# A cross-attention kernel: keys and scores in pieces of 512 and 384 columns instead of twice 448

## The chip, the cores and the metric

The kernel runs on one core of a Trainium2 chip. The metric is the time of one execution on the device in microseconds (us), as the median of several runs. A profile records one execution, instruction by instruction, for the engines TensorE (PE; its weight loads are PEld), VectorE (DVE), ScalarE (ACT), GpSimd (POOL) and the queue of SyncE (SP). The engines run side by side and wait for each other through semaphores.

## What is computed

64 tokens of width 512 pass through one layer: cross-attention to 6272 context rows (32 query heads, 8 key/value heads of width 128, rotary positions), then a small sparse mixing layer, then a stage with a Sinkhorn normalisation of 4 x 4 matrices. Nearly all of the time is cross-attention:

```python
q = (query @ wq).reshape(bs, sq, HQ, DK).transpose(0, 2, 1, 3)
k = (key @ wk).reshape(bs, sk, HKV, DK)
v = (value @ wv).reshape(bs, sk, HKV, DV)
...
q = apply_rope(q, pos)
k = apply_rope(k, curr_seq_pos + jnp.arange(sk))
scores = jnp.einsum('bhqd,bhkd->bhqk', q, k) / scale
attn = jax.nn.softmax(scores + m[:, None, :, :], axis=-1)
out = jnp.einsum('bhqk,bhkd->bhqd', attn, v)
```

## The kernel before

The context lies in 7 blocks (NB) of 896 columns (BK, seven tiles of 128). Within a block the 8 key/value heads are taken in 4 units of two heads, so there are 28 units, numbered u. Four query heads share a key/value head: 256 query columns (QC), in two halves i of 128.

Every large product is a split one. Each operand is kept as a high part of type float32r and the rest, the low part; `split_matmul` (lines 492 to 496) issues three matmuls: high x high, high x low, low x high. In the profile these are lines 494, 495 and 496, whatever the product is; the names of the tiles tell them apart.

A head's keys are made in two pieces of 448 columns (HB). A unit has four pieces i = 0 to 3: pieces 0 and 1 are the first head's two halves, 2 and 3 the second head's. A piece takes this way: TensorE projects it into p_kv[i] (`pe_project_k`, 12 matmuls of 448 columns); VectorE multiplies it with the cosines and sines into rc and rs (`k_rope`, three operations); GpSimd adds rc and rs (`rotate`, line 988); ScalarE copies the sum's high part to kt_hi (`act_k_hi`); GpSimd subtracts it, which leaves kt_lo (line 993). k_lo_ready counts the pieces that are done. Each of rc and rs has two places, so piece i waits until piece i - 2 is done with its own. Values take a similar way with 256-column matmuls, through the same p_kv banks (`pe_project_v`).

Scores (`pe_scores`) of one head and one half of its queries are two groups of three matmuls of 448 columns, one per key piece, into two banks of p_s. They wait for both pieces of the head, once. VectorE then adds the mask and takes the running extremum over all 896 columns (`mask_scores`, line 1136), ScalarE takes the exponential, ScalarE and VectorE write it as two float16 planes, DMAs turn the planes, ScalarE widens them to pt_hi and pt_lo (line 778), and TensorE multiplies them with the values (`pe_pv`, output p_o).

The order on each engine is written out by hand in slots, one for each head (s = 0 and 1 in a unit). On TensorE a slot (`pe_slot`) is: two small transposes that spread the rescaling factors (p_f, line 562); scores i = 0; a fill; scores i = 1; then outputs of the head before in two parts (12 and 9 matmuls) among further fills. In slot s = 0 the fills are this unit's four value pieces, in slot s = 1 the next unit's four key pieces: piece 0 between the two sets of scores, piece 1 after the second. So in slot s = 1 the sequence is transposes, scores, piece 0, scores, piece 1, outputs, piece 2, outputs, piece 3, and then the next unit's slot s = 0 starts with transposes and the scores that need pieces 0 and 1. On the other engines the steps of softmax and of keys and values follow each other in an equally fixed order. In the first block the projections of the queries and the splitting of the weights lie among these steps; the first scores also wait for q_lo_ready, whose work (`rotate_q`, tile qt_lo) stands on GpSimd behind pieces 0, 1 and 2. After the last block the output projection (lines 688 and 689, 512 columns) and the small layers follow.

Of the kernel before, what the change touches and what calls it, by code (L numbers as in the profile page):

```python
# [28 lines left out]
NB = KEYS // BK  # L29
HB = BK // 2  # L30
UNITS = HKV // 2
# [16 lines left out]
SPREAD_FLOOR = 80.0  # L48
assert NB * BK == KEYS and UNITS == 4


# [39 lines left out]
def perceiver(nc, A):  # L91
    with ExitStack() as ctx:
# [30 lines left out]

        R_ROPE = region(4 * (3 * BK + 4 * HB))
        R_ACC = region(4 * HKV * QC)
# [31 lines left out]
        def both(name, shape, where):  # L157
# [12 lines left out]
                         for early, wv, ct, kt, rope, wk in zip(wo_early, wo_wv, wo_ct, wo_kt, wo_rope, wo_wk))  # L170
# [15 lines left out]
                                   for k, name in enumerate(("mask_sb", "cos_sb", "sin_sb")))  # L186
        rc = place("rc", [P, 2, HB], F32, R_ROPE + 4 * 3 * BK)
        rs = place("rs", [P, 2, HB], F32, R_ROPE + 4 * (3 * BK + 2 * HB))
        rq = sb("rq", [P, QC])
# [308 lines left out]
        def pe_project_k(pe, b, g, i):  # L498

            u = UNITS * b + g  # L500
            head, half = 2 * g + i // 2, i % 2
            need(pe, v_lo_ready, 4 * (u - 1) + i + 1)
            if i < 2 and g == 0:
                tiles = KT * b + (i + 1) * KT // 2 + 1 - i
                pe.wait_ge(ctx_hi_ready, tiles)
                pe.wait_ge(ctx_lo_ready, tiles)
            if i == 0 and isinstance(b, int) and b == 0:
                pe.wait_ge(w_lo_ready, 2 * g + 1)
            cols = slice(half * HB, (half + 1) * HB)
            for c in range(DC):  # L510
                w = slice(head * DH, (head + 1) * DH)
                last = split_matmul(p_kv[i][:, 0:HB], wk_hi[:, c, w], wk_lo[:, c, w],
                                    ct_hi[:, c, cols], ct_lo[:, c, cols], c == 0, c == DC - 1)
            last.then_inc(k_projected, 1)
# [28 lines left out]
        def pe_scores(pe, b, g, s, i):  # L543

            u = UNITS * b + g
            h = 2 * u + s
            if i == 0:
                pe.wait_ge(k_lo_ready, 4 * u + 2 * s + 2)
                if isinstance(b, int) and b == 0:
                    pe.wait_ge(q_lo_ready, 2 * g + s + 1)  # L550
            need(pe, scores_masked, 2 * h + i)
            q = slice((2 * g + s) * QC + i * P, (2 * g + s) * QC + (i + 1) * P)
            for f in range(2):
                k = slice(f * HB, (f + 1) * HB)
                last = split_matmul(p_s[:, f, 0:HB], qt_hi[:, q], qt_lo[:, q], kt_hi[:, s, k], kt_lo[:, s, k], True, True)
            last.then_inc(scores_ready, 1)
# [207 lines left out]
        def act_k_hi(act, b, g, i):  # L764
            u = UNITS * b + g
            act.wait_ge(k_rotated, 4 * u + i + 1)
            f = i % 2
            nc.scalar.activation(kt_hi[:, i // 2, f * HB:(f + 1) * HB], rc[:, i % 2, 0:HB], ACT.Copy).then_inc(k_hi_ready, 1)  # L768

# [193 lines left out]
        def _(pool):  # L963
# [20 lines left out]
            def rotate(b, g, i):  # L984

                u = UNITS * b + g
                pool.wait_ge(k_products, 4 * u + i + 1)
                nc.gpsimd.tensor_tensor(rc[:, i % 2, 0:HB], rc[:, i % 2, 0:HB], rs[:, i % 2, 0:HB], ALU.add  # L988
                                        ).then_inc(k_rotated, 1)
                pool.wait_ge(k_rotated, 4 * u + i + 1)  # L990
                pool.wait_ge(k_hi_ready, 4 * u + i + 1)
                f = slice((i % 2) * HB, (i % 2 + 1) * HB)
                nc.gpsimd.tensor_tensor(kt_lo[:, i // 2, f], rc[:, i % 2, 0:HB], kt_hi[:, i // 2, f].bitcast(F32),  # L993
                                        ALU.subtract).then_inc(k_lo_ready, 1)
# [51 lines left out]
        def _(dve):  # L1046
# [46 lines left out]
            def k_rope(b, g, i):  # L1093

                u = UNITS * b + g
                dve.wait_ge(k_projected, 4 * u + i + 1)
                need(dve, k_lo_ready, 4 * u + i - 1)
                if i == 0 and g == 0:
                    dve.wait_ge(rope_loaded, 32 * (b + 1))
                f = slice((i % 2) * HB, (i % 2 + 1) * HB)  # L1100
                src = p_kv[i]
                nc.vector.tensor_tensor(rc[:, i % 2, 0:HB], src[:, 0:HB], cos_sb[:, f], ALU.mult)
                nc.vector.tensor_tensor(rs[0:HALF, i % 2, 0:HB], src[HALF:P, 0:HB], sin_sb[HALF:P, f], ALU.mult)
                nc.vector.tensor_tensor(rs[HALF:P, i % 2, 0:HB], src[0:HALF, 0:HB], sin_sb[0:HALF, f], ALU.mult)\  # L1104
                    .then_inc(k_products, 1)
# [18 lines left out]
            def mask_scores(b, g, s, i):  # L1124
# [6 lines left out]
                if i == 0:  # L1131
                    if g == 0 and s == 0:
                        dve.wait_ge(mask_loaded, 32 * (b + 1))
                    need(dve, scores_masked, 2 * h)
                need(dve, planes_ready, 2 * (h - 1) + i + 1)
                nc.vector.tensor_tensor_reduce(out=scores[:, i, :].rearrange("p (f n) -> p f n", f=2),  # L1136
                                               in0=p_s[:, :, 0:HB], in1=mask_sb[:, :].rearrange("p (f n) -> p f n", f=2),
                                               scale=-1.0, scalar=n_run[:, (b + 1) % 2, c], op0=ALU.add, op1=ALU.min,
# [363 lines left out]
```

## Time and profile before

| | |
|---|---|
| median of 3 runs | 1011.82 us (1011.64 to 1012.42) |
| the profiled execution | 1011.42 us, of which its span (first to last instruction) is 1009.6 us |
| PE busy | 932.3 us (92%), 6119 matmuls |
| PEld busy | 876.9 us (87%) |
| DVE busy | 755.1 us (75%) |
| ACT busy | 616.5 us (61%) |
| POOL busy | 324.2 us (32%) |
| TensorE clock granted, mean | 0.964 of full speed |

Busy is the time in which at least one instruction of an engine runs. Matmuls are pipelined: the recorded time of one goes beyond the start of the next, so a busy PE is not yet a PE at its peak, and the cost of a matmul in a stream is the time from its start to the start of the next. The mean clock is below 1 because of the last 80 us, where TensorE has little to do.

### The profile page before, as it was taken

What the parts mean: (1) busy time and instruction counts of PE and PEld (TensorE: products, weight loads), DVE (VectorE), ACT (ScalarE), POOL (GpSimd) and SP (SyncE); (2) the same over time, 40 slices, a digit from 0 to 9 for tenths busy, and PEclk for the clock granted to TensorE, in tenths of its full rate; (3) what the DMA queues carried; (4) which work ended last, traced back from release to release, by engine and by line L of the source; (5) the groups of instructions that cost most, each with busy time, mean ns of one, the idle gap of its engine ahead of it and who ended that gap; (6) DMA issues with size and microseconds to landing.
All of it is one profiled execution on the core that took longest, in us unless ns stands there. A gap on an engine that the chain in (4) does not pass through costs nothing.

```text
span 1009.6 us, 16960 instructions
## 1 busy us (share of the span) xinstructions
PE 932.3 (92%) x6119; PEld 876.9 (87%) x6119; DVE 755.1 (75%) x1463; ACT 616.5 (61%) x1002; POOL 324.2 (32%) x259
## 2 busy tenths in 40 slices
PE   5999999999999999999999999999999999998400
PEld 4999999999999999999999999999999999967300
DVE  6566668767897768877787777867878767866787
ACT  3375657676676677666686666766667667764200
POOL 3563553223443223442223432233432235500000
PEclk9999999999999999999999999999999999999655
DMA  9658565434536435445435433545435454492000
GB/s 277 143 121 175 118 152 87 95 88 75 107 70 105 93 54 105 86 90 100 70 79 112 85 85 67 111 82 109 74 64 112 106 125 107 64 285 73 1 0 6
DMA packets 256868, 99.88 MB, mean 99 GB/s; under 512 B 210448, under 2 KB 248208, under 8 KB 256784
## 3 DMA queue, kind: packets, MB, share of 16 engines
q1 hardware_dynamic: 256784, 98.79, 47.0%
q8 instruction: 49, 0.80, 0.3%
q14 instruction: 35, 0.29, 0.1%
HBM read 47.24 MB, written 0.13 MB: 47 GB/s over the span
## 4 chain that ended last, share of the span: by engine, by line
PE 85%; DVE 8%; POOL 2%; issue 2%; ACT 2%; DMA 1%; SPq 0%; DVEq 0%; POOLq 0%; ACTq 0%
PE p_kv L494 17%; PE p_kv L496 17%; PE p_kv L495 17%; PE p_s L494 5%; PE p_o L496 4%; PE p_o L494 4%; PE p_o L495 4%; PE p_s L496 4%; PE p_s L495 4%; DVE sx L1365 2%; PE p_f L538 2%; DVE sq L1370 2%; DVE sq L1371 1%; PE p_kv L641 1%; PE p_f L562 1%
## 5 line engine op out<-in xcount | busy, mean ns | idle before, releaser
L988 POOL TENSOR_TENSOR rc<-rc,rs 128x448 f32<-128x448 f32 x112 | 131.7, 1176 | 366.3 <-DVE rs L1104 366.1
L495 PE MATMUL p_kv<-wv_lo,ct_hi 128*128 128x256 f32 x784 | 221.8, 283 | 0.0
L494 PE MATMUL p_kv<-wv_hi,ct_hi 128*128 128x256 f32 x784 | 221.8, 283 | 0.0
L496 PE MATMUL p_kv<-wv_hi,ct_lo 128*128 128x256 f32 x784 | 221.8, 283 | 0.0
L993 POOL TENSOR_TENSOR kt_lo<-rc,kt_hi 128x448 fp32r<-128x448 f32 x112 | 152.9, 1366 | 152.8 <-ACT kt_hi L768 152.8
L1120 DVE SCALAR_TENSOR_TENSOR planes<-scores,planes 128x896 f16<-128x896 f32 x112 | 127.6, 1139 | 91.2 <-ACT planes L794 90.3
L494 PE MATMUL p_kv<-ct_hi,wk_hi 128*128 128x448 f32 x448 | 165.4, 369 | 5.4 <-DVE ct_lo L1073 5.3
L496 PE MATMUL p_kv<-ct_hi,wk_lo 128*128 128x448 f32 x448 | 164.8, 368 | 0.0
L495 PE MATMUL p_kv<-ct_lo,wk_hi 128*128 128x448 f32 x448 | 164.6, 368 | 0.0
L1136 DVE CUSTOM_DVE_ANT_0 scores<-p_s,mask_sb,n_run 128x896 f32<-128x896 f32 x112 | 128.7, 1149 | 45.9 <-PE p_s L496 44.6
L494 PEld LDWEIGHTS p_kv<-wv_hi,ct_hi 128*128 128x128 f32 x784 | 150.4, 192 | 0.5
L495 PEld LDWEIGHTS p_kv<-wv_lo,ct_hi 128*128 128x128 f32 x784 | 150.4, 192 | 0.5
L496 PEld LDWEIGHTS p_kv<-wv_hi,ct_lo 128*128 128x128 f32 x784 | 150.4, 192 | 0.0
L768 ACT ACTIVATE kt_hi<-rc 128x448 fp32r<-128x448 f32 x112 | 64.4, 575 | 123.8 <-POOL rc L988 123.8
L787 ACT ACTIVATE scores<-scores,n_run 128x896 f32<-128x896 f32 x112 | 115.5, 1031 | 0.0
L761 ACT ACTIVATE v_hi<-p_kv 128x512 fp32r<-128x512 f32 x112 | 60.2, 537 | 89.9 <-PE p_kv L496 67.5
L494 PE MATMUL p_o<-pt_hi,v_hi 128*128 128x256 f32 x392 | 111.4, 284 | 0.0
L496 PE MATMUL p_o<-pt_hi,v_lo 128*128 128x256 f32 x392 | 110.9, 283 | 0.0
L495 PE MATMUL p_o<-pt_lo,v_hi 128*128 128x256 f32 x392 | 110.8, 283 | 0.0
L794 ACT ACTIVATE planes<-scores 128x896 f16<-128x896 f32 x112 | 106.6, 952 | 3.5
L778 ACT ACTIVATE pt_hi<-turned 128x896 fp32r<-128x896 f16 x112 | 105.6, 943 | 1.3 <-DMA turned<-planes 1.3
L778 ACT ACTIVATE pt_lo<-turned 128x896 fp32r<-128x896 f16 x112 | 105.3, 941 | 0.0
(180 smaller groups left out, 1756.5 us busy)
## 6 DMA issues: line engine op xcount, KB each, us to landing
ctx_raw<-in_ctxT SPq DMA_DIRECT2D x49, 256.0 KB, 3.7
stage<-in_wq SPq DMA_DIRECT2D x16, 512.0 KB, 6.3
turned<-planes SPq DMA_TRANSPOSE x224, 3.0
cos_sb<-in_cosT SPq DMA_DIRECT2D x7, 448.0 KB, 3.7
sin_sb<-in_sinT SPq DMA_DIRECT2D x7, 448.0 KB, 5.3
mask_sb<-in_mask SPq DMA_DIRECT2D x14, 224.0 KB, 3.6
stage<-in_wk SPq DMA_DIRECT2D x4, 512.0 KB, 4.0
stage<-in_wv SPq DMA_DIRECT2D x4, 512.0 KB, 4.2
```

The source lines that it names most:

```text
L494: nc.tensor.matmul(out, w_hi, x_hi, start=start, stop=False)
L495: nc.tensor.matmul(out, w_hi, x_lo, start=False, stop=False)
L496: return nc.tensor.matmul(out, w_lo, x_hi, start=False, stop=stop)
L761: nc.scalar.activation(v_hi[:, 2 * i:2 * i + len(v_tiles(i)), :].rearrange("p t n -> p (t n)"), p_kv[i][:, 0:n], ACT.Copy).then_inc(v_hi_r ...
L768: nc.scalar.activation(kt_hi[:, i // 2, f * HB:(f + 1) * HB], rc[:, i % 2, 0:HB], ACT.Copy).then_inc(k_hi_ready, 1)
L778: nc.scalar.activation(dst[:, :, q], turned[:, i, plane, :, :], ACT.Copy, scale=1.0 / LIFT).then_inc(ready, 1)
L787: nc.scalar.activation(scores[:, i, :], scores[:, i, :], ACT.Exp, bias=n_run[:, b % 2, c], scale=-1.0, accum_out=rsum[:, c]).then_inc(prob ...
L794: nc.scalar.activation(planes[:, i, 0, :], scores[:, i, :], ACT.Copy, scale=LIFT).then_inc(plane_hi_ready, 1)
L988: nc.gpsimd.tensor_tensor(rc[:, i % 2, 0:HB], rc[:, i % 2, 0:HB], rs[:, i % 2, 0:HB], ALU.add).then_inc(k_rotated, 1)
L993: nc.gpsimd.tensor_tensor(kt_lo[:, i // 2, f], rc[:, i % 2, 0:HB], kt_hi[:, i // 2, f].bitcast(F32), ALU.subtract).then_inc(k_lo_ready, 1)
L1120: nc.vector.scalar_tensor_tensor(out=planes[:, i, 1, :], in0=scores[:, i, :], scalar=LIFT, in1=planes[:, i, 0, :], op0=ALU.mult, op1=ALU.s ...
L1136: nc.vector.tensor_tensor_reduce(out=scores[:, i, :].rearrange("p (f n) -> p f n", f=2), in0=p_s[:, :, 0:HB], in1=mask_sb[:, :].rearrange( ...
```

## The change

The two pieces of a head's keys get 512 and 384 columns. The same cuts hold for the projection, the rotation (its two buffers rc and rs become one row of 896 columns each, of the same total size), the split and the scores. The first group of scores waits for the first piece alone, the second for the second piece. The masking pass reads the scores' two banks as one run of 896 columns, since the first piece now fills the 512 columns of its bank.

```diff
-HB = BK // 2
+KEY_AT = (0, 4 * P, BK)
...
+def key_piece(i):
+    return slice(KEY_AT[i % 2], KEY_AT[i % 2 + 1])
...
-        R_ROPE = region(4 * (3 * BK + 4 * HB))
+        R_ROPE = region(4 * (3 * BK + 2 * BK))
...
-        rc = place("rc", [P, 2, HB], F32, R_ROPE + 4 * 3 * BK)
-        rs = place("rs", [P, 2, HB], F32, R_ROPE + 4 * (3 * BK + 2 * HB))
+        rc = place("rc", [P, BK], F32, R_ROPE + 4 * 3 * BK)
+        rs = place("rs", [P, BK], F32, R_ROPE + 4 * 4 * BK)
...
-            cols = slice(half * HB, (half + 1) * HB)
+            cols = key_piece(i)
...
-                last = split_matmul(p_kv[i][:, 0:HB], wk_hi[:, c, w], wk_lo[:, c, w],
+                last = split_matmul(p_kv[i][:, 0:cols.stop - cols.start], wk_hi[:, c, w], wk_lo[:, c, w],
...
             if i == 0:
-                pe.wait_ge(k_lo_ready, 4 * u + 2 * s + 2)
                 if isinstance(b, int) and b == 0:
                     pe.wait_ge(q_lo_ready, 2 * g + s + 1)
...
             for f in range(2):
-                k = slice(f * HB, (f + 1) * HB)
-                last = split_matmul(p_s[:, f, 0:HB], qt_hi[:, q], qt_lo[:, q], kt_hi[:, s, k], kt_lo[:, s, k], True, True)
+                if i == 0:
+                    pe.wait_ge(k_lo_ready, 4 * u + 2 * s + f + 1)
+                k = key_piece(f)
+                last = split_matmul(p_s[:, f, 0:k.stop - k.start], qt_hi[:, q], qt_lo[:, q], kt_hi[:, s, k], kt_lo[:, s, k], True, True)
...
-            nc.scalar.activation(kt_hi[:, i // 2, f * HB:(f + 1) * HB], rc[:, i % 2, 0:HB], ACT.Copy).then_inc(k_hi_ready, 1)
+            nc.scalar.activation(kt_hi[:, i // 2, f], rc[:, f], ACT.Copy).then_inc(k_hi_ready, 1)
...
-                nc.gpsimd.tensor_tensor(rc[:, i % 2, 0:HB], rc[:, i % 2, 0:HB], rs[:, i % 2, 0:HB], ALU.add
+                nc.gpsimd.tensor_tensor(rc[:, f], rc[:, f], rs[:, f], ALU.add
...
-                nc.gpsimd.tensor_tensor(kt_lo[:, i // 2, f], rc[:, i % 2, 0:HB], kt_hi[:, i // 2, f].bitcast(F32),
+                nc.gpsimd.tensor_tensor(kt_lo[:, i // 2, f], rc[:, f], kt_hi[:, i // 2, f].bitcast(F32),
...
-                nc.vector.tensor_tensor(rc[:, i % 2, 0:HB], src[:, 0:HB], cos_sb[:, f], ALU.mult)
+                nc.vector.tensor_tensor(rc[:, f], src[:, 0:n], cos_sb[:, f], ALU.mult)
...
-                nc.vector.tensor_tensor_reduce(out=scores[:, i, :].rearrange("p (f n) -> p f n", f=2),
-                                               in0=p_s[:, :, 0:HB], in1=mask_sb[:, :].rearrange("p (f n) -> p f n", f=2),
+                nc.vector.tensor_tensor_reduce(out=scores[:, i, :],
+                                               in0=p_s[:, :, :].rearrange("p f n -> p (f n)")[:, 0:BK], in1=mask_sb[:, :],
```

The number of matmuls, of the other operations and of the DMAs, and their order, stay as they are.

## Rows read from the trace of the kernel before

**Rows 1.** The page: busy time of each engine, and the chain that ended last.
```profile
PE 932.3 (92%) x6119; PEld 876.9 (87%) x6119; DVE 755.1 (75%) x1463; ACT 616.5 (61%) x1002; POOL 324.2 (32%) x259
...
PE 85%; DVE 8%; POOL 2%; issue 2%; ACT 2%; DMA 1%; SPq 0%; DVEq 0%; POOLq 0%; ACTq 0%
```

**Rows 2.** Groups by form, TensorE: line, operation, tiles, shape, count, busy us, mean ns.
```profile
L494 PE MATMUL p_kv<-ct_hi,wk_hi 128*128 128x448 f32 x448 | 165.4, 369 | 5.4 <-DVE ct_lo L1073 5.3
...
L494 PE MATMUL p_s<-kt_hi,qt_hi 128*128 128x448 f32 x224 | 88.4, 395 | 1.4 <-POOL qt_lo L981 0.8 <-POOL kt_lo L993 0.3 <-DVE n_run L1136 0.3
```

**Rows 3.** Timeline, TensorE, 256 and 512 columns: start us, us, line, operation, tiles.
```profile
119.76 0.28 PE L494 MATMUL p_kv<-wv_hi,ct_hi 128*128 128x256 f32 x1
...
122.88 0.28 PE L496 MATMUL p_kv<-wv_hi,ct_lo 128*128 128x256 f32 x1
...
907.74 0.39 PE L689 MATMUL p_kv<-wo_early_lo,acc 128*128 128x512 f32 x1
...
909.36 0.39 PE L688 MATMUL p_kv<-wo_hi_wv,acc 128*128 128x512 f32 x1
...
912.53 0.39 PE L688 MATMUL p_kv<-wo_hi_ct,acc 128*128 128x512 f32 x1
```

**Rows 4.** Timeline, TensorE: 448 columns in slot s = 1 of one unit.
```profile
523.67 0.37 PE L494 MATMUL p_kv<-ct_hi,wk_hi 128*128 128x448 f32 x1
...
527.39 0.37 PE L494 MATMUL p_kv<-ct_hi,wk_hi 128*128 128x448 f32 x1
...
531.30 0.37 PE L494 MATMUL p_kv<-ct_hi,wk_hi 128*128 128x448 f32 x1
...
533.53 0.36 PE L496 MATMUL p_kv<-ct_hi,wk_lo 128*128 128x448 f32 x1
```

**Rows 5.** Timeline, TensorE: transposes and scores at the start of that slot.
```profile
522.22 0.38 PE L562 MATMUL p_f<-ident,fac 128*128 128x128 f32 x2
522.36 0.45 PE L494 MATMUL p_s<-kt_hi,qt_hi 128*128 128x448 f32 x1
...
526.15 0.37 PE L494 MATMUL p_s<-kt_hi,qt_hi 128*128 128x448 f32 x1
```

**Rows 6.** Timeline, TensorE: starts of scores, at the first block's border and in mid-kernel.
```profile
161.21 0.47 PE L494 MATMUL p_s<-kt_hi,qt_hi 128*128 128x448 f32 x1 [0.29 <-DVE n_run L1136]
...
507.10 0.47 PE L494 MATMUL p_s<-kt_hi,qt_hi 128*128 128x448 f32 x1
...
537.25 0.38 PE L562 MATMUL p_f<-ident,fac 128*128 128x128 f32 x2
537.46 0.47 PE L494 MATMUL p_s<-kt_hi,qt_hi 128*128 128x448 f32 x1
```

**Rows 7.** Timeline, GpSimd: the subtractions of pieces 0 and 1 in that unit.
```profile
532.39 2.00 POOL L993 TENSOR_TENSOR kt_lo<-rc,kt_hi 128x448 fp32r<-128x448 f32 x1 [2.90 <-ACT kt_hi L768]
...
536.25 1.16 POOL L993 TENSOR_TENSOR kt_lo<-rc,kt_hi 128x448 fp32r<-128x448 f32 x1 [0.75 <-ACT kt_hi L768]
```

**Rows 8.** Timeline, VectorE: two sums of one column beside the longer subtraction.
```profile
533.29 2.23 DVE L1148 SCALAR_TENSOR_TENSOR l_run<-l_run,fac,rsum 128x1 f32<-128x1 f32 x2
```

**Rows 9.** Timeline, ScalarE: the last widening of probabilities ahead of the outputs.
```profile
539.91 0.94 ACT L778 ACTIVATE pt_lo<-turned 128x896 fp32r<-128x896 f16 x1
```

**Rows 10.** Groups by form: a product, the masking pass, a copy; idle before, releaser last.
```profile
L1102 DVE TENSOR_TENSOR rc<-p_kv,cos_sb 128x448 f32<-128x448 f32 x112 | 69.2, 618 | 24.3 <-PE p_kv L496 24.2
...
L1136 DVE CUSTOM_DVE_ANT_0 scores<-p_s,mask_sb,n_run 128x896 f32<-128x896 f32 x112 | 128.7, 1149 | 45.9 <-PE p_s L496 44.6 <-issue 0.3
...
L768 ACT ACTIVATE kt_hi<-rc 128x448 fp32r<-128x448 f32 x112 | 64.4, 575 | 123.8 <-POOL rc L988 123.8
```

**Rows 11.** Timeline, TensorE: the kernel's start, first key piece and first scores.
```profile
12.78 0.57 PE L495 MATMUL p_kv<-ct_lo,wk_hi 128*128 128x448 f32 x1
...
15.02 0.57 PE L495 MATMUL p_kv<-ct_lo,wk_hi 128*128 128x448 f32 x1
...
32.02 0.44 PE L494 MATMUL p_s<-kt_hi,qt_hi 128*128 128x448 f32 x1 [0.78 <-POOL qt_lo L981]
```

More of the change, by code:

```diff
@@ L500, in pe_project_k @@
             u = UNITS * b + g
-            head, half = 2 * g + i // 2, i % 2
+            head = 2 * g + i // 2
             need(pe, v_lo_ready, 4 * (u - 1) + i + 1)
@@ L766, in act_k_hi @@
             act.wait_ge(k_rotated, 4 * u + i + 1)
-            f = i % 2
-            nc.scalar.activation(kt_hi[:, i // 2, f * HB:(f + 1) * HB], rc[:, i % 2, 0:HB], ACT.Copy).then_inc(k_hi_ready, 1)
+            f = key_piece(i)
+            nc.scalar.activation(kt_hi[:, i // 2, f], rc[:, f], ACT.Copy).then_inc(k_hi_ready, 1)
         def act_pt(act, h, i):
@@ L987, in rotate @@
                 pool.wait_ge(k_products, 4 * u + i + 1)
-                nc.gpsimd.tensor_tensor(rc[:, i % 2, 0:HB], rc[:, i % 2, 0:HB], rs[:, i % 2, 0:HB], ALU.add
+                f = key_piece(i)
+                nc.gpsimd.tensor_tensor(rc[:, f], rc[:, f], rs[:, f], ALU.add
                                         ).then_inc(k_rotated, 1)
@@ L991, in rotate @@
                 pool.wait_ge(k_hi_ready, 4 * u + i + 1)
-                f = slice((i % 2) * HB, (i % 2 + 1) * HB)
-                nc.gpsimd.tensor_tensor(kt_lo[:, i // 2, f], rc[:, i % 2, 0:HB], kt_hi[:, i // 2, f].bitcast(F32),
+                nc.gpsimd.tensor_tensor(kt_lo[:, i // 2, f], rc[:, f], kt_hi[:, i // 2, f].bitcast(F32),
                                         ALU.subtract).then_inc(k_lo_ready, 1)
@@ L1099, in k_rope @@
                     dve.wait_ge(rope_loaded, 32 * (b + 1))
-                f = slice((i % 2) * HB, (i % 2 + 1) * HB)
+                f = key_piece(i)
+                n = f.stop - f.start
                 src = p_kv[i]
-                nc.vector.tensor_tensor(rc[:, i % 2, 0:HB], src[:, 0:HB], cos_sb[:, f], ALU.mult)
-                nc.vector.tensor_tensor(rs[0:HALF, i % 2, 0:HB], src[HALF:P, 0:HB], sin_sb[HALF:P, f], ALU.mult)
-                nc.vector.tensor_tensor(rs[HALF:P, i % 2, 0:HB], src[0:HALF, 0:HB], sin_sb[0:HALF, f], ALU.mult)\
+                nc.vector.tensor_tensor(rc[:, f], src[:, 0:n], cos_sb[:, f], ALU.mult)
+                nc.vector.tensor_tensor(rs[0:HALF, f], src[HALF:P, 0:n], sin_sb[HALF:P, f], ALU.mult)
+                nc.vector.tensor_tensor(rs[HALF:P, f], src[0:HALF, 0:n], sin_sb[0:HALF, f], ALU.mult)\
                     .then_inc(k_products, 1)
```

## The prediction

> **What bounds the kernel now.** The page comes first. TensorE is busy 932.3 of 1009.6 us, VectorE 75%, and the chain that ended last lies 85% on TensorE [rows 1]. So for nearly the whole span the kernel costs what TensorE's stream costs. A matmul's recorded duration (369 ns for 448 columns [rows 2]) overlaps the next one's, so what counts is the step from one start to the next, and that is read from TensorE's timeline.
>
> **Steps by width.** 256 columns: from 119.76 to 122.88 us lie 26 steps, 120.0 ns each. 512 columns in the same mode, in the output projection: 14 steps from 909.36 to 912.53 us, 226.4 ns; the seven before them, from 907.74 us, are dearer, 231.4 ns [rows 3]. 448 columns come in two moods. Behind a run of 256-column value matmuls 18 steps from 523.67 to 527.39 us cost 206.7 ns; elsewhere, 11 steps from 531.30 to 533.53 us cost 202.7 ns [rows 4]. A straight line through 256 and 512 rises 0.416 ns a column, which is the 2.4 GHz level, on a base of 13.6 ns, and gives 199.8 ns for 448. The 448-column matmul stands 2.9 to 6.9 ns above it. That excess is what the change can take away.
>
> **How much of the stream has this width.** Keys 3 x 448, scores 3 x 224 [rows 2]: 2016 matmuls, that become 1008 of 512 and 1008 of 384. I take one unit (two heads of one block, 28 in the kernel), from the scores at 507.10 us to those at 537.46 us: 30.36 us [rows 6]. Of its four key projections two are in each mood, and of its four sets of scores about half the steps. The mean of a 448 is (206.7 + 202.7) / 2 = 204.7 ns. The two sets that follow the small transposes hold one longer first step (522.36 to 523.67 us, 1.31 us for six, where six plain ones cost 1.24) [rows 4, 5]; that stays.
>
> **The widths after.** 512: 226.4 to 231.4 ns, both measured; I take 227.2, nearest to the longer stretch. 384: no row has it in this mode. Lower end 173.2 ns (the line); upper end 178.1 ns (the line and the mean excess of a 448, 4.9 ns). I take 173.2: the two widths that the trace shows on one base are whole multiples of 128, as 384 is, and 448 is not. That is the weakest step here; two points fix a line whatever lies between. A pair then costs 400.4 ns against 2 x 204.7 = 409.4, so 9.0 less; 1008 pairs give **-9.1 us**.
>
> The Trainium skill speaks against this: "TensorE: Matmul & The Clock Gate", section "Back-to-back issue gap", has the warm gap as N / 2.4 plus 2.5 ns, a straight line in N, by which two pieces of 448 cost what a 512 and a 384 cost. This trace agrees on the slope and not at 448, which stands 16 to 20 ns over N / 2.4 where 256 and 512 stand 13; by the rule the sum would be that of the second rival.
>
> **The wait.** The scores of a unit's first head wait for both key pieces of that head. The second is ready at 536.25 + 1.16 = 537.41 us [rows 7] and the first score matmul starts at 537.46 us. The transposes ahead of it start at 537.25, 0.21 us before [rows 6]; at the unit's other head the same transposes stand only 0.14 us before their scores [rows 5]. So TensorE stands still for 0.07 us, though the profile books nothing for it. 24 units repeat it; 0.07 x 24 = **-1.7 us** if it goes. It is small, but were it left in, faster matmuls would bring nothing: the loop key projection, VectorE, ScalarE, GpSimd, scores has no slack.
>
> What is late next is the second half of those scores, which still waits for the second piece. I measure from the end of key piece 0 on TensorE (526.15 us) [rows 5]. Before, the second piece is ready 11.26 us later. After, with the operations' own time in proportion to their columns (64 in 448, which is the upper end, as each has a fixed part): three rotation products, 3 x 0.09 = +0.26; ScalarE's copy +0.08 for piece 0 and -0.08 for piece 1; GpSimd's subtraction of piece 0 between +0.17 (of 1.16 us) and +0.29 (of its 2.00 us), taken as +0.20; addition and subtraction of piece 1, -0.17 each [rows 7, 10]. Net +0.12: ready at 11.38, matmul 0.05 later, at 11.43 us. TensorE itself gets there after scores 1.20, piece 1 2.08, outputs 12 x 0.12 = 1.44, piece 2 2.73, outputs 1.08, piece 3 2.08, transposes 0.14 and half the scores 0.76: 11.51 us. The wait is hidden, by 0.08 us; with the upper price of the subtraction it lacks 0.01. I book nothing and keep 0 to 0.1 us a unit (0 to 2.4 us) for the range. Behind this waiting matmul stands all of TensorE, and VectorE's masking of these scores.
>
> **The other engines.** Products, copies and GpSimd's operations keep their number and total columns, so their busy time stays. The masking pass reads its 896 columns as one run instead of two: taken as nothing, bounded by one step of its kind, +-0.05 us of 1.15, and VectorE stood idle 45.9 us ahead of this line [rows 10]. Piece 2, of 512 columns, is rotated some 0.5 us later, and ScalarE turns the probabilities behind its copy; it ends them at 540.85 us [rows 9], and the output matmuls that need them start at 537.46 + 1.32 (scores) + 24 x 0.12 (values) + 1.22 (scores) = 542.88 us. 2.0 us of cover, of which 0.5 and TensorE's own gain are used; uncovered it would cost its 0.5 us a unit. No DMA is moved, nor is a queue passed.
>
> **The start.** Here nothing hides the longer first piece. The first scores start at 32.02 us, held by qt_lo, which stands on GpSimd behind pieces 0, 1 and 2: 1408 columns instead of 1344. TensorE begins at its 1.2 GHz level (six steps from 12.78 to 15.02 us, 373 ns each) [rows 11] and is at the upper one when piece 0 ends, so its 12 x 64 more columns come at 0.44 ns, +0.34 us. Products +0.26, GpSimd's two operations net +0.33, copy +0.08: **+1.0 us**. TensorE is full from there, so it carries to the end.
>
> **The sum.** -9.1 - 1.7 + 1.0 = -9.8 us. At the border of the first block TensorE waits once for VectorE's masking (161.21 us) [rows 6], which doesn't get faster: one unit's gain, 0.4 us, is given back. -9.4 from the profiled execution's 1011.4 us (span 1009.6, 1.8 around it) is 1002.0; the median of the runs stands 0.4 higher, so **1002.4 us**.
>
> **Rivals.** *384 is dear too.* It carries 448's excess: 1008 x 4.9 ns = +4.9 us, **1007.3**. For it: nothing shows 384, and two widths on a line say little. *A straight line after all*, or both widths at their upper ends: 231.4 + 178.1 = 409.5 ns a pair, as before. Only the wait and the start remain: **1011.1**, no change. For it: 512 did cost 231.4 in a stretch where other engines worked. Against: 256 keeps 120.0 ns in the middle of the kernel. *GpSimd becomes the bound: slower.* The subtraction of piece 0 takes 2.00 us instead of 1.16, while VectorE's two tiny l_run operations stretch to 2.23 us [rows 7, 8]; the two engines hold each other up. If the moved times bring the second piece's addition or subtraction into that too, it ends 0.84 us later against a slack of 0.08: 0.76 x 24 = +18.2 us on 1002.4, **1020.6**. It decides from 0.08 + 9.4 / 24 = 0.5 us a unit. Against: the second subtraction already runs beside VectorE's products and takes 1.16 us. That the change doesn't do what it says can be left out: widths and waits are plain in the diff.
>
> **Chances.** Forecast 0.60, 384 dear 0.20, straight line 0.11, GpSimd 0.09. The range 998.5 to 1009.0 takes in the first two: below, 512 at 226.4 ns (0.8 us) and a 384 a little under the line; above, what may remain of the wait. About 0.2% (2 us) is what a measurement of this kernel can tell from no change: faster 0.81, same 0.11, slower 0.08.
>
> **What would show it.** In the trace of after: steps of 173 ns for 384 and 227 for 512 columns; a unit of 29.95 instead of 30.36 us; transposes 0.14 us before each set of scores that follows them; the first scores at 33.0 us; one 2-us operation of GpSimd in a unit and no more. A step of 178 ns, or a pause between the halves of the scores, would make the number wrong.

## The result, and the profile after

The changed kernel takes 1007.81 us in the median of 6 runs (1006.05 to 1009.3), the kernel before 1011.85 us (6 runs, 1011.64 to 1012.58). The ratio is 0.9963, with a 95% interval of 0.9953 to 0.9973: faster, by 4.0 us where 9.4 were forecast. The gain of the widths came to about half of its forecast, and three small losses were not in the sum. The profiled execution took 1007.07 us, with a span of 1005.3.

The page of the changed kernel, as [rows 1]:

```profile
PE 926.4 (92%) x6119; PEld 862.9 (86%) x6119; DVE 753.3 (75%) x1463; ACT 613.4 (61%) x1002; POOL 328.0 (33%) x259
...
PE 86%; DVE 7%; POOL 2%; issue 2%; ACT 1%; DMA 1%; SPq 0%; DVEq 0%; POOLq 0%; ACTq 0%
```

TensorE is still the bound, with 5.9 us less to do. The starts on its timeline give the steps. This is one clean unit in the middle of the changed kernel, slot s = 1, where [rows 4, 5] stood before (start us, us, line, operation, tiles):

```profile
250.09 0.38 PE L569 MATMUL p_f<-ident,fac 128*128 128x128 f32 x2
250.23 0.48 PE L500 MATMUL p_s<-kt_hi,qt_hi 128*128 128x512 f32 x1
...
251.55 0.39 PE L500 MATMUL p_kv<-ct_hi,wk_hi 128*128 128x512 f32 x1
...
254.31 0.39 PE L500 MATMUL p_s<-kt_hi,qt_hi 128*128 128x512 f32 x1
...
256.57 0.33 PE L500 MATMUL p_kv<-ct_hi,wk_hi 128*128 128x384 f32 x1
...
257.44 0.33 PE L502 MATMUL p_kv<-ct_hi,wk_lo 128*128 128x384 f32 x1
...
264.95 0.38 PE L569 MATMUL p_f<-ident,fac 128*128 128x128 f32 x2
265.09 0.47 PE L500 MATMUL p_s<-kt_hi,qt_hi 128*128 128x512 f32 x1
```

Three readings. From 256.57 to 257.44 us lie five steps of 384 columns, 174 ns each. Piece 0 (251.55 to 254.31 us) costs 230.0 ns a step instead of 227.2. And the transposes now stand 0.14 us ahead of the scores that follow them (264.95 and 265.09), where 0.21 us lay between them in [rows 6]: the wait is gone.

GpSimd in the same unit, against [rows 7]:

```profile
260.80 2.01 POOL L1000 TENSOR_TENSOR kt_lo<-rc,kt_hi 128x512 fp32r<-128x512 f32 x1 [2.82 <-ACT kt_hi L775]
...
264.48 1.01 POOL L1000 TENSOR_TENSOR kt_lo<-rc,kt_hi 128x384 fp32r<-128x384 f32 x1 [0.70 <-ACT kt_hi L775]
```

The second piece is done at 264.48 + 1.01 = 265.49 us. Its first use, the 384-column scores, comes 0.77 us behind 265.09, at 265.86 us. One operation of 2 us is left, as before.

At the start and in the last block stand two lines that have no partner before. TensorE's timeline of the changed kernel, and ScalarE's:

```profile
27.53 3.68 PE L544 MATMUL p_f<-xnT,stage 128*128 128x64 f32 x32
33.09 0.68 PE L500 MATMUL p_s<-kt_hi,qt_hi 128*128 128x512 f32 x1 [1.88 <-POOL qt_lo L988]
33.57 0.63 PE L501 MATMUL p_s<-kt_lo,qt_hi 128*128 128x512 f32 x1
34.00 0.63 PE L502 MATMUL p_s<-kt_hi,qt_lo 128*128 128x512 f32 x1
34.43 0.52 PE L500 MATMUL p_s<-kt_hi,qt_hi 128*128 128x384 f32 x1
34.75 0.52 PE L501 MATMUL p_s<-kt_lo,qt_hi 128*128 128x384 f32 x1
...
69.39 0.47 PE L500 MATMUL p_s<-kt_hi,qt_hi 128*128 128x512 f32 x1
...
843.11 0.34 PE L502 MATMUL p_s<-kt_hi,qt_lo 128*128 128x384 f32 x1
844.21 0.35 PE L500 MATMUL p_o<-pt_hi,v_hi 128*128 128x256 f32 x1 [0.76 <-issue]
```

```profile
840.53 1.90 ACT L813 ACTIVATE wo_hi_wv<-wo_early 128x2048 fp32r<-128x2048 f32 x1
...
843.17 0.93 ACT L785 ACTIVATE pt_lo<-turned 128x896 fp32r<-128x896 f16 x1
```

The idle time ahead of the first scores grew from 0.78 us [rows 11] to 1.88, and the steps behind them are 0.43 us for 512 columns (33.57 to 34.00) and 0.32 us for 384 (34.43 to 34.75), nearly twice those in mid-kernel. In the last block TensorE stops for 1.10 - 0.17 = 0.93 us for the probabilities: the outputs wait for both parts of them, and ScalarE ends the second, pt_lo, at 843.17 + 0.93 = 844.10 us.

The view of stretches gives the granted clock (columns: stretch, its length, busy time of PE, PEld, DVE, ACT, POOL with counts, granted clock, DMA share, GB/s). First the kernel before, then the changed one:

```profile
33.30:36.60 3.30, 3.30 (x30) 3.29 (x28) 1.16 (x2) 1.27 (x3) 2.28 (x3) 1.00 0.00 0
930.40:933.80 3.40, 3.40 (x13) 2.17 (x13) 0.42 (x1) 0.00 (x0) 0.00 (x0) 0.50 0.00 0
```

```profile
33.30:36.60 3.30, 3.30 (x12) 3.01 (x12) 1.98 (x4) 0.70 (x2) 2.39 (x3) 0.50 0.00 0
930.40:933.80 3.40, 2.03 (x10) 1.02 (x8) 1.68 (x5) 1.28 (x3) 0.00 (x0) 1.00 0.00 0
```

Behind the longer pause the changed kernel's clock stands at 1.2 GHz from 33.3 to 36.6 us, 12 matmuls where before 30 ran. In the small layers it is the other way: this execution of before fell to 1.2 GHz for 3.4 us, and this execution of the changed kernel did not. That second difference is not the change's. Of the ten profiles in this document that end as the kernel before does, four have this fall and six do not; from the start of the last unit to the end the four take 138.1 to 138.3 us, the six 136.3 to 136.8.

The span, cut at the starts of the scores that open the units (us, before and after):

| stretch | before | after | difference |
|---|---|---|---|
| start to first scores | 32.02 | 33.09 | +1.08 |
| first unit | 34.87 | 36.29 | +1.42 |
| units 1 and 2 | 74.82 | 74.55 | -0.28 |
| unit 3, to the border of the first block | 31.37 | 30.61 | -0.77 |
| units 4 to 25 | 668.07 | 663.35 | -4.72 |
| unit 26, in the last block | 30.37 | 31.10 | +0.73 |
| last unit and all that follows | 138.11 | 136.30 | -1.81 |
| span | 1009.63 | 1005.28 | -4.35 |

A clean unit falls from 30.364 to 30.10 us, -0.26. The unit that crosses a block's border, one in four, falls by only about 0.1.

### The profile page after: what moved, and what is told of

It reads as the page before. It is cut to its first block, busy times and chain, and to the rows that moved or that the text cites. A ratio compares the mean times of both kernels' runs of the same rounds, so it can differ in the third digit from the quotient of the medians.

```text
span 1005.3 us, 16960 instructions
## 1 busy us (share of the span) xinstructions
PE 926.4 (92%) x6119; PEld 862.9 (86%) x6119; DVE 753.3 (75%) x1463; ACT 613.4 (61%) x1002; POOL 328.0 (33%) x259
## 4 chain that ended last, share of the span: by engine, by line
PE 86%; DVE 7%; POOL 2%; issue 2%; ACT 1%; DMA 1%; SPq 0%; DVEq 0%; POOLq 0%; ACTq 0%
PE p_kv L500 18%; PE p_kv L501 18%; PE p_kv L502 18%; PE p_s L500 5%; PE p_o L502 5%; PE p_o L501 4%; PE p_o L500 4%; PE p_s L502 4%; PE p_s L501 4%; DVE sx L1373 2%; PE p_f L544 2%; DVE sq L1378 2%; DVE sq L1379 1%; PE p_kv L648 1%; PE p_f L569 1%
## 5 line engine op out<-in xcount | busy, mean ns | idle before, releaser
L996 POOL TENSOR_TENSOR rc<-rc,rs 128x512 f32<-128x512 f32 x112 | 128.8, 1150 | 337.8 <-DVE rs L1112 337.8
L1000 POOL TENSOR_TENSOR kt_lo<-rc,kt_hi 128x512 fp32r<-128x512 f32 x112 | 159.4, 1423 | 174.9 <-ACT kt_hi L775 174.9
L500 PE MATMUL p_kv<-ct_hi,wk_hi 128*128 128x512 f32 x448 | 163.7, 365 | 5.5 <-DVE ct_lo L1080 5.5
L501 PE MATMUL p_kv<-ct_lo,wk_hi 128*128 128x512 f32 x448 | 163.7, 365 | 0.0
L502 PE MATMUL p_kv<-ct_hi,wk_lo 128*128 128x512 f32 x448 | 163.4, 365 | 0.0
L775 ACT ACTIVATE kt_hi<-rc 128x512 fp32r<-128x512 f32 x112 | 64.0, 571 | 126.6 <-POOL rc L996 126.6
L500 PEld LDWEIGHTS p_kv<-ct_hi,wk_hi 128*128 128x128 f32 x448 | 84.9, 189 | 13.4 <-issue 5.8
```

Of the source, the lines that this page charges most:

```text
L500: nc.tensor.matmul(out, w_hi, x_hi, start=start, stop=False)
L501: nc.tensor.matmul(out, w_hi, x_lo, start=False, stop=False)
L502: return nc.tensor.matmul(out, w_lo, x_hi, start=False, stop=stop)
L775: nc.scalar.activation(kt_hi[:, i // 2, f], rc[:, f], ACT.Copy).then_inc(k_hi_ready, 1)
L996: nc.gpsimd.tensor_tensor(rc[:, f], rc[:, f], rs[:, f], ALU.add).then_inc(k_rotated, 1)
L1000: nc.gpsimd.tensor_tensor(kt_lo[:, i // 2, f], rc[:, f], kt_hi[:, i // 2, f].bitcast(F32), ALU.subtract).then_inc(k_lo_ready, 1)
```

## The experiments

**The changed kernel again**, beside the next three on one chip.

> The changed kernel itself, for comparison on this chip with the runs beside it. Expected 1006 to 1009 us, 0.3 to 0.6% under the kernel before. Its runs so far spread over 3 us (1006.05 to 1009.3) where those of before spread over 1 us; if the granted clock's falls near 33 us and near 930 us are the cause, a profile that lacks the fall at 33 us has a first unit near 34.8 us, one that has it 36.3 us.

1007.11 us (1006.76 to 1009.45), ratio 0.9961 (0.9949 to 0.9973). The kernel before, run beside it, spread from 1009.96 to 1012.58, so the narrow spread of its first six runs was luck. This profile had the clock fall of the small layers (927.9 to 931.3 us) as well as the one at the start, and took 1008.83 us. Both kernels' runs lie in two groups: of the changed kernel four at 1006.76 to 1007.17 us and two at 1008.83 and 1009.45, of the kernel before five at 1009.96 to 1010.79 us and seven at 1011.80 to 1012.58. The profiles suggest that the upper groups are the runs with the fall. The medians of the lower groups differ by 3.6 us, those of the upper by 3.0. So part of the first six runs' 4.0 us is luck too.

**The waits alone**, in the kernel before, with 448 columns throughout:

```diff
-                pe.wait_ge(k_lo_ready, 4 * u + 2 * s + 2)
...
             for f in range(2):
+                if i == 0:
+                    pe.wait_ge(k_lo_ready, 4 * u + 2 * s + f + 1)
```

> The kernel before, with only the separate waits added: two pieces of 448 columns, each group of scores waits for its own piece. Theory of the small stall: TensorE loses 0.07 to 0.08 us in each of 24 units and 0.5 us once at the border of the first block, so 1011.8 - 1.9 - 0.4 = 1009.5 us, and the transposes stand 0.14 us before every set of scores. Rival: the widths brought all of the change's gain and the waits none, then 1011.8. Second rival: freed of the wait the loop speeds up on its own and this alone gives 1007.8.

1008.24 us (1006.93 to 1009.66), ratio 0.9971 (0.9959 to 0.9983). TensorE's timeline of this kernel, the scores at the start of two units that follow each other:

```profile
505.16 0.45 PE L494 MATMUL p_s<-kt_hi,qt_hi 128*128 128x448 f32 x1
...
535.44 0.45 PE L494 MATMUL p_s<-kt_hi,qt_hi 128*128 128x448 f32 x1
```

This unit is 30.28 us; the mean of units 4 to 25 is 30.27 us, where it was 30.37. So of the 4.7 us by which the median of the whole change lies under the kernel before, beside it, 3.6 come without touching a width. A unit gains 0.09 us by it, not 0.07; unit 3 gains 0.57. The first scores also come 0.40 us earlier (31.62 us), but that is not shown to be the waits' doing: in the seven profiles with a first unit of 448 columns they start anywhere from 31.29 to 32.27 us. Group by group (three runs at 1006.93 to 1007.61 us, three at 1008.88 to 1009.66), the waits give 3.2 and 2.6 us of the whole change's 3.6 and 3.0.

**The widths alone**: the changed kernel with the one joint wait put back, the reverse of the diff above.

> The changed kernel with the one wait of before: pieces of 512 and 384 columns, all scores of a head wait for both pieces. In the changed kernel the second piece of a unit is ready 11.18 us after the end of key piece 0 and the scores begin 10.78 us after it. If the chain over VectorE, ScalarE and GpSimd sets the loop, each unit waits 0.4 to 0.5 us longer: unit 30.5 to 30.6 us, 1007.8 + 24 x 0.45 = 1018.6 us, slower than before. Rival: the chain gives way too, as the engines have slack, and the time stays within 2 us of the changed kernel, 1006 to 1010.

1018.60 us (1017.2 to 1019.85), ratio 1.0073 (1.0059 to 1.0088). TensorE's timeline, and GpSimd's operation that releases it:

```profile
511.18 0.38 PE L568 MATMUL p_f<-ident,fac 128*128 128x128 f32 x2
511.78 0.50 PE L500 MATMUL p_s<-kt_hi,qt_hi 128*128 128x512 f32 x1 [0.22 <-POOL kt_lo L999]
```

```profile
510.72 1.01 POOL L999 TENSOR_TENSOR kt_lo<-rc,kt_hi 128x384 fp32r<-128x384 f32 x1 [0.70 <-ACT kt_hi L774]
```

0.60 us now lie between the transposes and the scores instead of 0.14, and a unit takes 30.57 us. Without separate waits the new widths make the kernel slower: TensorE reaches the scores earlier, and the second piece is not ready. The separate waits make 11.5 us of difference to the new widths.

**The start, kept awake.** Dummy transposes fill the pause ahead of the first scores:

```diff
             pe_project_q(pe, 1)
+            keep_awake(14)
```

> The changed kernel with 14 small transposes on TensorE in the pause of 2.16 us ahead of the first scores; they fit into the pause. Theory: the first unit takes 36.29 us instead of 34.87 because the granted clock fell to half at 33.25 us, after this pause; then with the transposes the clock stays at full, the first unit takes 34.7 us and the time is 1.5 us less than the changed kernel's. Rival: the first unit is longer because its own pieces are, then 36.3 us and no change of the time.

1006.82 us (1006.25 to 1007.4), ratio 0.9955 (0.9942 to 0.9968). Timeline of TensorE, and the stretch in which the changed kernel ran at 0.50:

```profile
32.16 1.70 PE L657 MATMUL p_s<-ident 128*128 128x128 f32 x14
33.93 0.50 PE L500 MATMUL p_s<-kt_hi,qt_hi 128*128 128x512 f32 x1
...
68.69 0.47 PE L500 MATMUL p_s<-kt_hi,qt_hi 128*128 128x512 f32 x1
```

```profile
33.30:36.60 3.30, 3.23 (x24) 2.86 (x22) 2.31 (x4) 0.53 (x1) 2.60 (x4) 1.00 0.00 0
```

The first unit is 68.69 - 33.93 = 34.76 us, 1.5 less than 36.29, as expected of a clock that doesn't fall. But the first scores came 0.84 us later than in the changed kernel, and not for the transposes: in this execution TensorE's clock rose to 2.4 GHz in the first piece at 18.5 us instead of 16.2, so that qt_lo was ready only at 33.87 us. That is ahead of the edit. It hid half of the gain in this profile. The median lies only 0.3 us under the changed kernel's where 1.5 were expected; the other four runs have no profile, so why stays open. And as the clock rose at another time here, this profile alone does not show that the transposes kept it up; the kernel with the first unit in pieces of 448, below, bears on the same question by another way.

**A stream of every width, with all else silent.** 348 more matmuls at the kernel's end (6467 in all instead of 6119, so fewer than the 440 named in the expectation), of the same mode, each with its weight load, while no other engine works:

```diff
+            def widths(*seq):
+                for n, count in seq:
+                    for m in range(count):
+                        j = m // 3 % 7
+                        a = acc2[j][:, (1 if m % 3 == 2 else 0), :, :].rearrange("p s t -> p (s t)")
+                        x = (wo_lo if m % 3 == 1 else wo_hi)[3][:, j, 0:n]
+                        nc.tensor.matmul(p_s[:, m % 2, 0:n], a, x, start=True, stop=True)
+            widths((256, 60), (512, 24), (256, 24), (512, 12), (384, 12), ...
```

> The changed kernel with some 440 more matmuls of the same mode appended after its last one, when no other engine works: runs of 256, 512, 384, 448, 320, 416 and 480 columns, high and low parts as in the kernel's own sets of three; the time of the whole is of no account. In the kernel 512 columns cost 229.5 ns on the mean of the key projections, 233 to 236 at the start of a set and 226.7 at its end. Theory of the change of width: a stream takes some steps to settle after its width changes, so here too the first 512s behind 256 or 384 cost 233 to 236 ns and a long run settles at 226.7. Rival, contention with the other engines: 226.7 from the first step on. For 448 the first theory of the prediction (a width of no whole 128 is dear) wants 203 to 207 here, and 416, 480 and 320 above the line through 256 and 512 as well; if 448 lies at 200 here, its excess came from the surroundings.

The stretch as a whole, then the entry from 256 into 512 columns and the first 384s (rows marked x2 hold two matmuls, so the steps are read between the single ones, which are three apart):

```profile
1012.00:1066.00 54.00, 53.08 (x292) 48.63 (x290) 0.00 (x0) 0.00 (x0) 0.00 (x0) 1.00 0.00 1
```

```profile
1012.45 0.40 PE L768 MATMUL p_s<-wo_ct_lo,acc 128*128 128x512 f32 x1
...
1013.14 0.39 PE L768 MATMUL p_s<-wo_ct_lo,acc 128*128 128x512 f32 x1
...
1013.83 0.39 PE L768 MATMUL p_s<-wo_ct_lo,acc 128*128 128x512 f32 x1
...
1014.51 0.39 PE L768 MATMUL p_s<-wo_ct_lo,acc 128*128 128x512 f32 x1
...
1017.23 0.39 PE L768 MATMUL p_s<-wo_ct_lo,acc 128*128 128x512 f32 x1
...
1024.19 0.52 PE L768 MATMUL p_s<-wo_hi_ct,acc 128*128 128x384 f32 x2
...
1025.23 0.56 PE L768 MATMUL p_s<-wo_hi_ct,acc 128*128 128x384 f32 x2
```

Settled, a 512 takes (1017.23 - 1014.51) / 12 = 226.7 ns and a 384 takes (1025.23 - 1024.19) / 6 = 173.3 ns: both are what the line through 256 and 512 gives. But the first two sets of three cost 0.69 us each and the later ones 0.68. Step by step, the 512s behind 256 columns cost 233, 236, 228, 233, 231 ns and then 226.7; behind 384 columns it is nine that are mostly dearer (229, 234, 235, 225, 230, 236, 229, 232, 231); the 384s behind 512 cost 171, 175, 178, 185, 175, 182 ns and then 173.3. So behind a change of width the stream needs five to nine matmuls to settle. The changed kernel's piece 2, which also follows 256-column matmuls but runs beside all the other engines, does the same:

```profile
259.27 0.40 PE L501 MATMUL p_kv<-ct_lo,wk_hi 128*128 128x512 f32 x1
...
259.97 0.39 PE L501 MATMUL p_kv<-ct_lo,wk_hi 128*128 128x512 f32 x1
...
260.65 0.39 PE L501 MATMUL p_kv<-ct_lo,wk_hi 128*128 128x512 f32 x1
261.33 0.39 PE L501 MATMUL p_kv<-ct_lo,wk_hi 128*128 128x512 f32 x1
```

Three steps of 0.70, 0.68, 0.68 us here, 0.69, 0.69, 0.68 there. The single steps of the busy kernel are those of the silent stream to 1 or 2 ns: piece 2 steps at 233, 236, 229, 232, 231 ns, piece 0 behind 384 columns at 229, 233, 236, 224, 231, 236, 228, 233, 231. The dearer steps are the stream's own, and contention with the other engines, the rival, is out. All widths, settled, in ns a step, and what stands above N / 2.4:

| columns | 256 | 320 | 384 | 416 | 448 | 480 | 512 |
|---|---|---|---|---|---|---|---|
| step | 120.0 | 146.7 | 173.3 | 188.3 | 202.7 or 206.7 | 216.7 | 226.7 |
| above N / 2.4 | 13.3 | 13.3 | 13.3 | 15.0 | 16.0 or 20.0 | 16.7 | 13.3 |

448 keeps its two moods in silence too: 206.7 behind 384 columns, 202.7 behind 256. The kernel before agrees: the cheap steps of [rows 4] follow output matmuls of 256 columns directly, and the dear ones follow scores of 448 that stand behind the transposes. So the prediction had the neighbours the wrong way round when it put the dear mood behind 256 columns; its mean of 204.7 ns is not touched by that. That 448 is off the line is confirmed. That this goes by whole multiples of 128, which the prediction gave as its reason for 384, is not: 320 is on the line as well.

**The first unit in pieces of 448**, all others in 512 and 384:

```diff
-def key_piece(i):
-    return slice(KEY_AT[i % 2], KEY_AT[i % 2 + 1])
+def key_piece(i, u):
+    at = KEY_AT if u else (0, BK // 2, BK)
+    return slice(at[i % 2], at[i % 2 + 1])
```

> The changed kernel with the kernel's first unit alone in two pieces of 448 columns. Theory: the longer pieces 0 and 2 put the first scores off by 1.1 us, and the longer pause makes the clock fall, 1.5 us in the first unit; so here the first scores start at 32.0 us, the first unit takes 34.9 us, and the time is 2.5 us under the changed kernel's. Rival: start and first unit are no matter of the pieces, then no more than 0.3 us.

1004.59 us (1004.22 to 1006.67), ratio 0.9937 (0.9924 to 0.9951). TensorE's timeline:

```profile
32.19 0.47 PE L500 MATMUL p_s<-kt_hi,qt_hi 128*128 128x448 f32 x1 [0.43 <-POOL qt_lo L988]
...
66.95 0.47 PE L500 MATMUL p_s<-kt_hi,qt_hi 128*128 128x512 f32 x1
```

The scores start 0.90 us earlier, and the first unit takes 34.76 us: the pause is 0.43 us, and the clock stays up. Both losses of the start are gone. The link between pause and fall holds over all the profiles: in the five profiles with a first unit of 512 and 384 columns and no transposes in the pause, it lasts 1.43 to 2.00 us and the fall is there each time; in the seven with 448 it lasts 0.43 to 0.82 us and the fall never comes.

**The large copy of the last block moved**, ScalarE's copy of 2048 columns ahead of the copy of piece 2:

```diff
-                    keys(2)
...
                         act_wo_hi(act, 0)
+                    keys(2)
```

> The changed kernel with one operation of ScalarE in the last block (the high part of the first group of output weights, 1.90 us) issued ahead of the copy of key piece 2 instead of behind it; nothing is added or removed. Theory: in this one unit TensorE waits 0.93 us for the probabilities, which ScalarE turns behind that operation; now ScalarE does it while it would wait for GpSimd, the unit takes 30.1 to 30.2 us instead of 31.10, the time falls by 0.9 us. Rival: TensorE waits there for the values or another engine, then 31.1 stays.

ScalarE's timeline, and TensorE's where 0.93 us had been lost:

```profile
837.99 1.90 ACT L813 ACTIVATE wo_hi_wv<-wo_early 128x2048 fp32r<-128x2048 f32 x1
...
841.15 0.94 ACT L785 ACTIVATE pt_lo<-turned 128x896 fp32r<-128x896 f16 x1
```

```profile
842.38 0.33 PE L502 MATMUL p_s<-kt_hi,qt_lo 128*128 128x384 f32 x1
842.55 0.28 PE L500 MATMUL p_o<-pt_hi,v_hi 128*128 128x256 f32 x1
```

The pause is gone (0.17 us from the last score to the first output), and unit 26 takes 30.10 us instead of 31.10. The median did not follow: 1007.60 us (1007.04 to 1007.81), ratio 0.9964 (0.995 to 0.9977). Its profiled execution also had the fall of the clock in the small layers. One microsecond in one unit is smaller than what that fall adds or not; the timeline shows the gain, the median does not. All five runs have a mean granted clock of 0.962 or 0.963, as have the three runs of the changed kernel at 1008.55 to 1009.30 us; against those the times do lie about 1 us lower.

**Both together.**

> The last two edits together on the changed kernel. They lie at different ends of the kernel and should add: 2.5 + 0.9 = 3.4 us under the changed kernel's 1007.1 to 1007.8, so 1004.0 us. If the first gives only what the clock gives, 1005.5.

1003.92 us (1003.05 to 1005.67), ratio 0.9934 (0.992 to 0.9948). First scores at 31.29 us, first unit 34.77, unit 26 30.10 us; this profile had no fall in the small layers.

**One change of width less** in the version before: in the slot that begins behind 256-column matmuls, the first scores take the 384 group first, so that the 512 group meets the 512s of piece 0.

```diff
-            for f in range(2):
+            for f in ((1, 0) if (s, i) == (1, 0) else (0, 1)):
```

> On the version with the first unit in 448 columns and the earlier copy of output weights: the first scores of a unit's second head issue their 384-column group before their 512-column one, so that the projection of key piece 0, of 512 columns, follows matmuls of its own width. Theory of the change of width (some nine steps to settle after each change): piece 0 costs 12 x 226.7 = 2.72 us instead of 2.76 us, its first steps are 226 to 227 ns, while the scores ahead of it keep their sum within 0.02 us; a clean unit takes 30.06 instead of 30.10 us, the kernel 1 us less. Rival: the slow steps belong to the place in the schedule (what reads the memories at that time), then piece 0 starts with 229, 233, 236 ns as before and the unit stays at 30.10 us.

TensorE's timeline of this kernel:

```profile
248.33 0.40 PE L500 MATMUL p_s<-kt_hi,qt_hi 128*128 128x512 f32 x1
...
249.02 0.40 PE L500 MATMUL p_kv<-ct_hi,wk_hi 128*128 128x512 f32 x1
...
251.76 0.39 PE L500 MATMUL p_s<-kt_hi,qt_hi 128*128 128x512 f32 x1
```

A clean unit takes 30.06 instead of 30.10 us, as expected. Piece 0 takes 2.74 us instead of 2.76, not 2.72, and its first steps are 236, 228, 233, 230 ns, not 226 to 227: the three 512s of the scores ahead of it (241, 224, 231 ns) are too few to settle. The other 0.02 us come from the scores (1.30 us instead of 1.32). So the dear steps moved with the change of width and did not stay in their place in the schedule, which is against the rival. In the runs the gain is not seen: 1004.47 us (1003.2 to 1004.95), ratio 0.9933 (0.9919 to 0.9947), no better than the version before.

**The small layers kept awake longer**, to take the chance out of the end: `keep_awake(20)` becomes `keep_awake(36)`, first without and then with the new order of scores.

```diff
-            keep_awake(20)
+            keep_awake(36)
```

> The same version with 36 instead of 20 small transposes behind the output projection, which fill TensorE's pause of 1.9 us there. Theory of the spread: the runs of the changed kernels lie 1.5 to 2.5 us apart in two groups because in some executions the granted clock falls to half for 3.4 us behind this pause and makes the matmuls of the mixing layer slow (last scores' unit to end 138.1 us with the fall, 136.5 us without). Then here no profile has the fall, the slower group is gone, and the median is 1003.2 us with a spread under 1.2 us. Rival: the spread has another cause, two groups remain.

> Both edits together. If both theories hold, 1002.2 us, 0.95% under the kernel before; if neither, 1003.9 us.

Without the new order 1003.83 us (1003.39 to 1004.7), ratio 0.9926 (0.9913 to 0.994). With it **1002.99 us (1002.81 to 1003.5), ratio 0.9918 (0.9905 to 0.9932)**, the lowest of all, 8.8 us below the kernel before, run beside it. Both medians lie above what was expected (1003.2 and 1002.2 us). Neither profile has the short fall, but two of the three profiles of the versions with the earlier copy had none without the longer filling either. The spreads of 1.3 and 0.7 us, where the changed kernel's was 2.7, do not prove the cure: the kernel with only the copy moved spread over 0.8 us with the old filling. The new order differs by 0.84 us here and by 0.55 us the other way without the longer filling, so its 28 x 0.04 = 1.1 us rests on the timelines alone.

## Why the prediction was right in its direction and wrong in its size

**Right: 448 is dear, and 384 is on the line.** The steps in the trace of after (174 ns), and 173.3 ns settled in silence, are what the prediction took from two points, and "384 is dear too" falls: by it a step would be 178. The unit's key projections fall from 9.83 to 9.70 us.

**Right: the waits.** The second piece is ready 11.18 us after piece 0 ends (254.31 to 265.49 us), where 11.38 were worked out, and the matmul that needs it starts 11.55 us after, where 11.51 were. The pause between the halves was foreseen as hidden by 0.08 us and in a clean unit is hidden by more; at the blocks' borders it is not hidden, see below. "GpSimd becomes the bound" did not come: its second subtraction stays at 1.01 us. The kernel with the joint wait shows how near it was, 1018.60 us. The wait's own gain was too small in the sum, 0.09 us a unit and not 0.07, plus 0.57 us in unit 3, at the first block's border.

**Wrong: "A pair then costs 400.4 ns", and with it "-9.1 us".** This is the step that failed. It gave each matmul the step of a settled stream. The keys and scores of this kernel come as 3 to 12 matmuls of one width between others, and the change adds boundaries: where 448 followed 448, 384 now mostly follows 512 or 512 follows 384. From each unit's timeline: 24 key matmuls of 512 cost 229.5 ns and 24 of 384 cost 174.6 ns, 9.70 us against 48 x 200.2 = 9.61; the scores cost 5.06 us against 5.10 - 12 x 0.009 = 4.99. That is 0.16 us a unit, 4.5 us over 28 units, about half of what the prediction asked from the widths. The prediction had seen the effect and set it aside: the seven dearer steps ahead of the settled ones, 231.4 ns [rows 3], were read as a stretch in which other engines worked, though in the trace they stand right behind 128-column transposes, and 227.2 was taken as nearest to the longer stretch. The silent stream shows such steps without any other engine, and the kernel with the scores in another order shows a unit shorter by 0.04 us for one boundary less.

**Missing: the clock at the start.** "+1.0 us" was near for the first scores (+1.08 between these two profiles; the means of the seven profiles with 448 and the six with 512 and 384 lie 1.2 us apart). That the pause in front of them would grow from 0.78 us followed from the same rows, and the sum took "TensorE is full from there" for granted. The granted clock then stood at 1.2 GHz for 3.4 us, which costs 1.4 to 1.5 us (36.29 us against 34.76 or 34.77 in all kernels that avoid it). The Trainium skill bears on this: "TensorE: Matmul & The Clock Gate", section "Back-to-back issue gap", gives the gap of an isolated matmul as N / 1.2 ns when cold (1.2 GHz) and N / 2.4 + 2.5 ns when warm (2.4 GHz). This case's trace agrees with the first: 0.43 us for 512 columns and 0.32 us for 384 at 1.2 GHz are N / 1.2 with nothing above. With the second these streams do not agree: 13.3 ns are measured above N / 2.4, not 2.5.

**Missing: ScalarE's cover in the last block.** "2.0 us of cover" was read from one unit in mid-kernel. In unit 26 the same queue holds a copy of 1.90 us between piece 2's copy and the probabilities. Piece 2 came later, the copy with it, and 0.93 us of TensorE were uncovered; the move of that copy gives 1.00 us back.

**Wrong at the blocks' borders: "The wait is hidden".** The six units from 4 to 25 that cross a border gain 0.1 us instead of 0.26. With the waits alone they gain as much as the others, so this is the widths'. In one of them, on TensorE and on GpSimd:

```profile
295.75 0.40 PE L502 MATMUL p_s<-kt_hi,qt_lo 128*128 128x512 f32 x1
296.04 0.44 PE L500 MATMUL p_s<-kt_hi,qt_hi 128*128 128x384 f32 x1
```

```profile
294.97 1.01 POOL L1000 TENSOR_TENSOR kt_lo<-rc,kt_hi 128x384 fp32r<-128x384 f32 x1 [0.70 <-ACT kt_hi L775]
```

The second piece is ready at 295.98 us, 11.57 us after piece 0 ended (284.41 us), and the second half of the scores starts at 296.04: this is the pause that the prediction called hidden. With the longer first step behind it, it costs some 0.16 us. VectorE's split of a context tile (ct_lo, 0.68 us) stands ahead of the first rotation there, which may be the cause; that was read and not tried. About 1 us in all. Against it, at the first block's border the sum gave a unit's gain of 0.4 us back, and that unit gained 0.77.

**The sum by its terms**, forecast and measured in the profiles: widths -9.1, of which some 4.6 remained; waits -1.7, and -2.7 (units 3 to 26); start +1.0, and +1.1; nothing for the clock, +1.5; nothing for the last block, +1.0; nothing for the borders, +1.0. That is -2.7 us, and the two profiles' spans, without the 1.8 us by which the small layers differed by chance, give -2.5. The medians' -4.0 is larger, and the groups of runs with and without the fall give -3.0 and -3.6; the fall accounts for part of the difference, and the rest, some 0.5 to 1 us, is not explained. Either way the new widths, with what they cost at the start, in the last block and at the borders, brought nearly nothing; the waits brought the gain.

**What stays open.** Why 448, 416 and 480 stand above the line and 320 does not, why 448 has two moods, and what in TensorE takes five to nine matmuls to settle. Also what causes the pause at the borders, why filling the pause at the start gained so little in the median, and whether the longer filling in the small layers prevents the fall there.

## What to carry to other kernels

Cost a matmul by the step of its own neighbourhood: look for the steps just behind a change of width, not only for the settled ones, and count the changes that an edit adds. A cover read in one unit holds for that unit; go through the units that carry extra work (the first, the last, those at borders) and look for the longest operation of the queue that covers you. And when a start moves by a microsecond, look at the pause that grows ahead of the full stream, because the clock may fall there. Separate waits for separate pieces cost nothing and brought most of the gain here.

## What the runs showed of the hardware that had not been expected

- The step by width is not one line: 13.3 ns above N / 2.4 at 256, 320, 384 and 512 columns, 15.0 at 416, 16.0 or 20.0 at 448, 16.7 at 480, with every other engine idle and the clock at 1.00.
- A change of width makes the next matmuls of 512 columns dearer, 228 to 236 ns in most of them instead of 226.7: five behind 256 columns, nine behind 384. The same steps come in the silent stream and in the busy kernel.
- At 1.2 GHz the steps were N / 1.2 with nothing above (0.43 and 0.32 us for 512 and 384 columns); the 13.3 ns were seen at the upper level only.
- Pauses of 1.43 to 2.00 us ahead of the first scores came with 3.4 us at 1.2 GHz in five profiles of five, pauses of 0.43 to 0.82 us with none in seven.
- In the small layers the same kernel had such a fall of 3.4 us in one execution and none in another (1.8 us between the two ends). With 16 more dummy transposes the spread of five runs was 1.3 and 0.7 us; without them it was 0.8 to 3.3 us, so that this cures it is not shown.
